# Narrower mask products in the second layer, and the expert weights' loading and splitting placed earlier

**Trace summary.** One profiled execution on the slowest core, in us unless ns is written; L12 is line 12 of the kernel. 1 busy time (PEld: TensorE's weight loads), 2 busy tenths in 40 slices (PEclk: granted clock), 3 DMA queues, 4 the chain that ended last, 5 costly groups with the idle time before them and its releaser, 6 DMA issues.

```text
span 1544.1 us, 28943 instructions
## 1 busy us (share of the span) xinstructions
PE 1323.9 (86%) x9511; PEld 1067.9 (69%) x9512; DVE 882.9 (57%) x3145; ACT 552.5 (36%) x997; POOL 378.3 (24%) x537
## 2 busy tenths in 40 slices
PE   0577799999999999999899999865279999999994
PEld 0465678777777777777777777654158888888883
DVE  4246577777777777777776776734823333333331
ACT  1133244444444444444444444323422222222221
POOL 6001012122122122123122222211213333333332
PEclk9799899999999999999999999967579999999997
DMA  3331524524524524534444433223442222322224
GB/s 124 83 98 50 145 82 117 161 66 131 159 64 128 161 71 121 158 82 120 120 120 120 117 97 104 76 53 113 180 144 48 48 48 49 52 50 48 48 48 130
DMA packets 73863, 151.92 MB, mean 98 GB/s; under 512 B 12299, under 2 KB 51900, under 8 KB 70236
## 3 DMA queue, kind: packets, MB, share of 16 engines
q1 hardware_dynamic: 60078, 131.77, 29.6%
q0 software_dynamic: 13680, 18.77, 7.1%
HBM read 96.99 MB, written 55.33 MB: 99 GB/s over the span
## 4 chain that ended last, share of the span: by engine, by line
PE 63%; DMA 11%; DVE 9%; SPq 5%; ACT 4%; issue 4%; POOL 2%; POOLq 0%; DVEq 0%; ACTq 0%
PE bank L1226 6%; PE unit L1226 6%; PE unit L1106 5%; DMA qst<-mT 4%; PE bank L1082 4%; PE bank L997 4%; PE bank L1029 4%; PE bank L1019 4%; PE unit L1241 3%; PE bank L1241 3%; ACT prob L832 3%; PE unit L1107 3%; DMA qd<-qhl 3%; PE bank L1119 3%; SPq L548 2%
## 5 line engine op out<-in xcount | busy, mean ns | idle before, releaser
L832 ACT ACTIVATE prob<-unit 128x768 f32<-128x768 f32 x256 | 207.8, 812 | 207.4 <-PE unit L1109 201.4
L1107 PE MATMUL unit<-qst,kst 128*128 128x256 f32 x512 | 201.8, 423 | 0.0
L1106 PE MATMUL unit<-mask_t,identb 128*128 128x384 bf16 x512 | 173.2, 338 | 28.4 <-DMA qst<-mT 24.1
L1466 DVE TENSOR_REDUCE mx<-unit 128x2 f32<-128x512 f32 (+1 forms) x256 | 175.4, 685 | 3.4 <-PE unit L1055 2.5
L1055 PE MATMUL unit<-kst,qst 128*128 128x256 f32 (+1 forms) x512 | 159.0, 369 | 0.0
L1054 PE MATMUL unit<-mask_s,identb 128*128 128x256 bf16 (+1 forms) x512 | 138.1, 289 | 4.7 <-DVE mx L1466 4.3
L1461 DVE COPY scls<-bank 128x2 f32<-128x2 f32 x256 | 39.8, 155 | 152.3 <-PE bank L1048 150.3
L443 POOL TENSOR_TENSOR idle<-small 128x1 f32<-128x1 f32 x159 | 30.2, 190 | 388.2 <-DMA acc<-yo,orow 169.6
L1082 PE MATMUL bank<-prob,v 128*17 128x256 f32 (+1 forms) x2048 | 110.6, 334 | 12.9 <-ACT prob L832 6.3
L765 POOL DMA_INDIRECT acc<-yo,orow x72 | 112.7, 1565 | 11.8 <-issue 2.5
L1109 PE MATMUL unit<-qst,kst 128*128 128x128 f32 x512 | 115.1, 225 | 0.0
(11 more groups left out here) (269 smaller groups left out, 2972.1 us busy)
## 6 DMA issues: line engine op xcount, KB each, us to landing
qst<-qd SPq DMA_DIRECT2D x124, 256.0 KB
qd<-qhl SPq DMA_DIRECT2D x32, 512.0 KB, 2.9
kst<-kd SPq DMA_DIRECT2D x60, 258.0 KB, 5.5
xin<-in_x SPq DMA_DIRECT2D x32, 384.0 KB, 6.7
xt<-hs SPq DMA_DIRECT2D x72, 132.0 KB, 2.1
kd<-khl SPq DMA_DIRECT2D x16, 516.0 KB, 3.9
w13l<-in_w SPq DMA_DIRECT2D x8, 1024.0 KB, 12.9
kst<-kd SPq DMA_DIRECT2D x64, 64.5 KB, 3.0
```

Source lines behind the costliest of these rows:

```text
L832: act.activation(prob[p % 4][:], unit[1][:, :, 0:TC], ACT.Exp).then_inc(sem("exp"), 1)
L1106: pe.matmul(o[:, 0:TC], identb[:], mask_t[:, a], start=True, stop=False)
L1107: pe.matmul(o[:, 0:2 * P], kst[held][:, key_place(n, a), 2:P + 2], qst[held][:, n], start=False, stop=False)
L1466: dve.tensor_reduce(z.mx[:, 1, heads], far[:, :, skip:KC], AX.X, ALU.max).then_inc(sem("max"), 1)
```

**Timings so far.**

- median of 3 runs: 1545.49 us (1543.42 to 1546.62)
- the profiled execution: its time, its span: 1546.01 us, 1544.1 us
- mean granted clock of TensorE: 0.951
- TensorE matmul busy: 1323.9 us (86%), 9511 instructions
- TensorE weight load busy: 1067.9 us (69%), 9512 instructions
- VectorE, ScalarE, GpSimd busy: 882.9, 552.5, 378.3 us
- chain that ended last, by engine: TensorE 63%, DMA 11%, VectorE 9%, the SyncE queue 5%, ScalarE 4%
- mask product of `scores_T` (L1106): 512 times, mean 338 ns
- mask product of `scores`, far part (L1054): 512 times, mean 289 ns

**Task.**

```python
# layer 1: windowed causal attention (128 back), 16 heads of 16
allowed = (j <= i) & (i - j < WINDOW)
scores = jnp.where(allowed[None, None], scores, NEG_INF)
# layer 2: causal attention, 16 query heads, 4 key/value heads
causal = jnp.tril(jnp.ones((S, S), dtype=bool))
scores = jnp.where(causal[None, None], scores, jnp.finfo(scores.dtype).min)
probs = jax.nn.softmax(scores, axis=-1)
# experts: the two best of 8 for every token
g = jax.nn.silu(h @ w1.T) * (h @ w3.T)
out = out + jnp.einsum('tf,hf->th', g, w2[e]) * wfull[:, e:e + 1]
```

**Patch.** In layer 2 the far part of `scores` and all of `scores_T` write the mask only over the blocks that lie on the diagonal; where a block without mask stands beside one with it, their product is made in two instructions. Layer 1's instructions stay the same. The loads of `w13` go out during the last attention turn, and half of `w2` after the last outputs; two of the eight low parts (experts 1 and 3) are computed by GpSimd from a scaled copy that ScalarE writes in addition, and expert 0 is split in the last turn. Several buffers change places in SBUF so that the weights find room.

```diff
@@ the lists of steps
-                     9: ["rank"], 10: ["drank", "scatter"], 11: ["weights"]}
+                     9: ["rank"], 10: ["drank", "scatter"]}
+        LAST_WEIGHTS = {0: ["lnm"], 1: ["load0"], 2: ["load1"], 5: ["load2"], 6: ["load3"], 9: ["load4"], 10: ["load5"], 11: ["load6"],
+                        12: ["load7", "split0"], 14: ["rest0"]}
...
-                + run(None, (1, 1, 1), None, [(1, 0, LAST_BACK)])
-                + [(1, 1, x) for x in ("pv31", "o2", "split0", "n2", "tr_o2", "split1", "out2", "split2", "sum3", "split3", "xn", "tr_x",
-                                       "split4", "lgt", "split5", "choose", "rank", "drank", "scatter", "split6", "split7")])
+                + run(None, (1, 1, 1), None, [(1, 0, LAST_BACK), (1, 1, LAST_WEIGHTS)])
+                + [(1, 1, x) for x in ("pv31", "o2", "split1", "split2", "w2_first", "n2", "rest1", "tr_o2", "rest2", "split3", "split4",
+                                       "out2", "sum3", "rest3", "rest4", "split5", "xn", "tr_x", "rest5", "split6", "split7", "rest6",
+                                       "lgt", "choose", "rank", "drank", "scatter")])
@@ SyncE's queue
-            def weights(i, s):
-
-                sp.wait_ge(sem("bands"), 1)
+            def weight_scales(i, s):
                 sp.dma_start(lnm[:], ln2).then_inc(sem("lnm"), 16)
-                sp.wait_ge(sem("scat0"), 64 * ITERS + 16)
-                sp.wait_ge(sem("res_saved0"), 16 * ITERS + 1)
-                for e in range(NE):
-                    if e == NE // 2:
-                        sp.wait_ge(sem("st"), 2 * B * PAIRS)
-                    sp.dma_start(w13l[:, e].bitcast(F32), w13[:, :, e]).then_inc(sem(f"w13_{e}"), 16)
+
+            def weights(e):
+                sp.wait_ge(sem("st"), (2 * B - 1) * PAIRS)
+                sp.dma_start(w13l[:, e].bitcast(F32), w13[:, :, e]).then_inc(sem(f"w13_{e}"), 16)
+
+            def down_weights(i, s):
+                sp.wait_ge(*written(i, s, "o2b"))
+                sp.dma_start(w2s[:, 0:FT // 2], w2[:, 0:FT // 2]).then_inc(sem("w2"), 16)
...
-            sp.dma_start(w2s[:], w2).then_inc(sem("w2"), 16)
+            sp.dma_start(w2s[:, FT // 2:], w2[:, FT // 2:]).then_inc(sem("w2"), 16)
@@ GpSimd
+            def weights_low(e):
+                for k in range(KT):
+                    pool.wait_ge(sem("w13_scaled"), KT * (e // 2) + k + 1)
+                    pool.tensor_tensor(w13l[:, e, k], w13l[:, e, k].bitcast(F32), w13h[:, e, k].bitcast(F32), ALU.subtract)                        .then_inc(sem("w13_split"), 1)
@@ ScalarE, weights_high
-                act.wait_ge(sem("st"), (2 * B - 1) * PAIRS)
+                act.wait_ge(sem("st"), (2 * B - (e == 0)) * PAIRS)
+                if e == NE - 2:
+                    act.wait_ge(sem("scat0"), 64 * ITERS + 16)
+                    act.wait_ge(sem("res_saved0"), 16 * ITERS + 1)
                 for k in range(KT):
                     act.activation(w13h[:, e, k], w13l[:, e, k].bitcast(F32), ACT.Copy, scale=lnm[:, k:k + 1])\
                         .then_inc(sem("w13_high"), 1)
+                    if e in (1, 3):
+                        act.activation(w13l[:, e, k].bitcast(F32), w13l[:, e, k].bitcast(F32), ACT.Copy, scale=lnm[:, k:k + 1])\
+                            .then_inc(sem("w13_scaled"), 1)
@@ TensorE, scores
-                    pe.matmul(bank[u][:, skip:KC], identb[:], mask_s[:, a, QC + skip:SC], start=True, stop=False)
-                    ins = pe.matmul(bank[u][:, skip:KC], qst[held][:, n, P:2 * P], kst[held][:, key_place(n, a), skip:KC],
+                    masked = (skip, QC)[a]
+                    pe.matmul(bank[u][:, masked:KC], identb[:], mask_s[:, a, QC + masked:SC], start=True, stop=False)
+                    if a == 1:
+                        pe.matmul(bank[u][:, 0:masked], qst[held][:, n, P:2 * P], kst[held][:, key_place(n, a), 0:masked],
+                                  start=False, stop=False)
+                    ins = pe.matmul(bank[u][:, masked:KC], qst[held][:, n, P:2 * P], kst[held][:, key_place(n, a), masked:KC],
                                     start=False, stop=True)
@@ TensorE, scores_T
-                    pe.matmul(o[:, 0:TC], identb[:], mask_t[:, a], start=True, stop=False)
-                    pe.matmul(o[:, 0:2 * P], kst[held][:, key_place(n, a), 2:P + 2], qst[held][:, n],
-                              start=False, stop=False)
+                    blocks = slice(0, 3, 1 + a)
+                    pe.matmul(o[:, 0:TC].rearrange("p (b c) -> p b c", b=3)[:, blocks], identb[:],
+                              mask_t[:, a].rearrange("p (b c) -> p b c", b=3)[:, blocks], start=True, stop=False)
+                    for b in range(0, 2, 2 - a):
+                        width = (2 * P, P)[a]
+                        pe.matmul(o[:, b * P:b * P + width], kst[held][:, key_place(n, a), 2:P + 2],
+                                  qst[held][:, n, b * P:b * P + width], start=False, stop=False)
@@ VectorE
-            for e in range(NE - 2):
-                share[f"split{e}"] = lambda i, s, e=e: weights_low(e)
+            for e in (0, 2, 4, 5, 6):
+                share[f"rest{e}"] = lambda i, s, e=e: weights_low(e)
...
-            for e in (NE - 2, NE - 1):
-                weights_low(e)
+            weights_low(NE - 1)
```

More of the change, by code:

```diff
@@ L38 @@
 MT += MT % 2
-GAP = 1488
+GAP = 1920
 EPAIRS = (MT - 4) // 2
@@ L127, in vit_tower @@
         cls_res = sb(root, "cls_res", [P, D])
+        lnm = sb(root, "lnm", [P, KT])
         unit = [root.enter_context(nc.psum_tensor(f"unit{n}", [P, 2, 512], F32)) for n in range(2)]
@@ L134, in vit_tower @@
         A = ExitStack()
-        shift = sb(A, "shift", [P, 3, P])
+        shift = sb(A, "shift", [P, 4, P])
         prefix = sb(A, "prefix", [P, 2, P], BF16)
@@ L150, in vit_tower @@
         w_gate = sb(A, "w_gate", [P, KT, NE])
-        vc = [sb(A, f"vc{a}", [P, NH, HD + 1]) for a in range(2)]
+        vc = [None, sb(A, "vc1", [P, NH, HD + 1])]
         class Slot:
@@ L208, in vit_tower @@
             if s == 0:
-                late(z)
-            if s == 0:
                 qst = [sb(A, "qst0", [P, NH, 2 * P], F32R)]
                 kst = [sb(A, "kst0", [P, NH, KC], F32R)]
+                late(z)
         qst.append(sb(A, "qst1", [P, NH, 2 * P], F32R))
         kst.append(sb(A, "kst1", [P, NKV, KC], F32R))
+        vc[0] = sb(A, "vc0", [P, NH, HD + 1])
         gray_raw = sb(A, "gray_raw", [P, NT, HW + 2])
@@ L220, in vit_tower @@
         tmpf = sb(A, "tmpf", [P, NT, D])
-        mT = [sb(A, f"mT{n}", [8, 2 * P]) for n in range(2)]
+        mT = [shift[0:8, 2 * n:2 * n + 2].rearrange("p a b -> p (a b)") for n in range(2)]
         ra = sb(A, "ra", [P, 4, NT * 20 * 8])
@@ L224, in vit_tower @@
         rot_rows = sb(A, "rot", [P, NT, 20 * HD])
-        late(slots[1])
         prob = [sb(A, f"prob{n}", [P, 2, TC]) for n in range(4)]
         stage = sb(A, "stage", [P, 1024])
+        late(slots[1])
         band_raw = qkv_rows[:].rearrange("p t h d -> p (t h d)").rearrange("p (f x c) -> p f x c", f=2, x=3)
@@ L236, in vit_tower @@
         M = ExitStack()
-        lnm = sb(M, "lnm", [P, KT])
+        sb(M, "maxima", [P, 4, P])
         nt = sb(M, "nt", [P, NE])
@@ L260, in vit_tower @@
         sb(M, "gap", [P, GAP])
+        w13h = sb(M, "w13h", [P, NE, KT, 2 * FFN], F32R)
         w13l = sb(M, "w13l", [P, NE, KT, 2 * FFN], F32R)
-        w13h = sb(M, "w13h", [P, NE, KT, 2 * FFN], F32R)
         w2s = sb(M, "w2s", [P, FT, NE, D])
@@ L492, in load @@
                     sp.dma_start(z.xin[:, t], src).then_inc(sem(f"xin{s}"), 16)
-            for dst, src in ((shift[:], c_shift),
+            for dst, src in ((shift[:, 0:3], c_shift),
                              (taps[:], scharr.rearrange("f o y x -> o (f y x)").partition_broadcast(P)
@@ L590, in residual @@
                     .then_inc(sem(f"res_saved{s}"), 16)
-            def weights(i, s):
-                sp.wait_ge(sem("bands"), 1)
+            def weight_scales(i, s):
                 sp.dma_start(lnm[:], ln2).then_inc(sem("lnm"), 16)
-                sp.wait_ge(sem("scat0"), 64 * ITERS + 16)
-                sp.wait_ge(sem("res_saved0"), 16 * ITERS + 1)
-                for e in range(NE):
-                    if e == NE // 2:
-                        sp.wait_ge(sem("st"), 2 * B * PAIRS)
-                    sp.dma_start(w13l[:, e].bitcast(F32), w13[:, :, e]).then_inc(sem(f"w13_{e}"), 16)
+            def weights(e):
[4 more added lines that the diff above has]
+                sp.dma_start(w2s[:, 0:FT // 2], w2[:, 0:FT // 2]).then_inc(sem("w2"), 16)
             turned_maxima = {f"mt{n}{a}": lambda i, s, a=a, n=n: maxrows(i, s, a, n)
                              for a in range(2) for n in range(QUADS)}
-            go_through(sp, {"weights": weights, "load": load, "gray_l": halo, "xn": residual,
+            go_through(sp, {"lnm": weight_scales, "w2_first": down_weights, "load": load,
```

(9 more changed lines are left out.)

**After the run.** New time over old: 1.0081, so slower.

The changed kernel took 1557.4 us (median of 5 runs, 1556.42 to 1563.05) against 1545.49 us before (5 runs, 1543.42 to 1549.26): a ratio of 1.0081, 95% interval 1.006 to 1.0101. It is slower by about 12 us.

The account below looks back on a forecast made before the run. It took the kernel as bound by TensorE in the body and by a chain of loads, splits and VectorE steps in the tail. Sum: 1545.5 + 3 - 12.5 = 1536 us, range 1521 to 1546.

Parts of the forecast that it names:

- masks and products cost 0.03 us more a head, some 8 us on TensorE, +3 us in the sum: Body, layer 2: far groups 0.01 and turned groups 0.02 us longer for each of 256 heads, from badly covered weight loads.
- that discount: Body: waits absorb part of some 8 us more on TensorE, so +3 us was taken, with possible misjudgement included.
- the change takes 130 mask columns from the far group and 128 from the turned one: Body, layer 2: narrower masks take 0.11 us of columns from a head, but put short products in a row.
- the tail gains about 13 us, less one or two in the last turn: Tail: earlier weights, moved splits and earlier w2 gain about 13 us; loads beside the maxima's small transfers may take some back.
- VectorE's wait of 13.87 us for the first split: Tail: VectorE waits for the weights' late DMA; with the weights there, the last outputs start about 6 us sooner.
- TensorE's wait for `w2`: Tail: half of w2 lands earlier, so the roughly 4 us that TensorE still waits of its 12.30 us load go.
- The one or two us for the last turn: Last attention turn: loads beside the maxima's small transfers may take one or two us back from the tail's gain.
- the term for the moved splits: Tail: two expert splits to GpSimd, one into the turn, 2.48 us each on VectorE; less ScalarE's copies, net 3 to 4 us.
- the strongest way to slower: Whole kernel: added instructions expose full loads and weights' loads hold up the last turn, +20 against -12, 1553 us; slower 0.09.

**Why the prediction was wrong.**

**The main cause of the measured outcome.** Layer 2's narrower masks made the kernel slower, because the split products beside them expose loads of TensorE's weights. For each head TensorE works through a far group (`scores`: mask and products of the far columns) and a turned group (`scores_T`: mask and products); a group's cost is the distance from its start to the next one's. A load of a 128x128 f32 block takes about 0.107 us and is hidden only as long as the product ahead of it streams; 128 columns stream in about 0.053 us (with the products split, narrowing the turned mask from 384 to 256 columns took its group from 0.453 us to 0.402). With only the masks and products changed, the kernel took 1568.5 us against 1551.11 (ratio 1.0127), and its far and turned groups 0.298 and 0.402 us a head against 0.247 and 0.349. That the load is what costs was shown by adding three short products to the far group: 0.583 us a head when each loaded 128 columns, 0.477 when each loaded 64 with the same streams, and 1619.87 against 1592.96 us. The moved loads and splits gave part of it back: with them alone the kernel took 1540.6 us against 1551.11. The Trainium skill, page "TensorE: Matmul & The Clock Gate", section "LDWEIGHTS (loading the stationary operand)", gives a load as its columns divided by 1.2, in ns; by that page 128 columns are an estimate of 107 ns. The runs agree: 0.106 us for two half loads.

**Step: masks and products cost 0.03 us more a head, some 8 us on TensorE, +3 us in the sum.** This step failed, and it turned the sign. The mechanism was the right one, a second short product that doesn't cover the next load, but the load was put at 0.09 us, read from the excess of the near group (a 260-column mask and two products of 130), where one load alone is exposed. It is 0.107, and the changed groups expose it two times each. Part of the miss is the reading: one distance of 0.28 us was taken for that group, and the mean of 103 of them in the kernel before is 0.293. By the forecast's own working that is a load of 0.10 us, and the change comes to about 0.07 us a head, some 18 us, instead of 0.03 and 8. Measured, the far group came to 0.30 us (0.26 was said) and the turned one to 0.40 (0.37 was said): 0.105 us a head, 27 us on TensorE. By the last maxima 20.3 us of it had reached the path. Then the sum took 3 us for a term that it had itself worked out as 8; that discount had no row behind it, and the body's stretches in which TensorE waits absorbed only about a quarter.

**Step: the change takes 130 mask columns from the far group and 128 from the turned one.** The forecast's own sum already let the narrow far mask stand at the price of the load behind it, 0.09 us, and not at its stream, so it expected some 0.02 us from the 130 columns. They save nothing. With the products split and the masks at full width the far group took 0.297 us, with narrow masks 0.299; the longer mask had been covering the load behind it. Only the turned group gives its 128 columns back (0.453 to 0.402 us).

**Step: the tail gains about 13 us, less one or two in the last turn.** Right in direction and about in size. With the tail's part alone the kernel took 1540.6 us against 1551.11, 9 us less (6 to 12); the 12.5 us that the forecast's sum took lies at the edge. Its parts: VectorE's wait of 13.87 us for the first split went, and the last sums were taken 7.6 us sooner after they were copied out (6 was said). TensorE's wait for `w2` went, 4.64 us (4 was said). The one or two us for the last turn came true in size, as from the last maxima to the last copied sums it took 17.22 us against 15.07. Their cause was put down to transfers, and none stands in the chain there; TensorE's granted clock was 0.53 in that stretch against 0.73, its busy time 13.69 us against 11.55, and what kept the clock down stays open. But the term for the moved splits, a net 3 to 4 us from less work on VectorE, failed: from the taking of the last sums to the first expert product the changed kernel took 48.2 us against 46.4, so 1.8 us more. While GpSimd computes its two low parts, VectorE's steps stretch: the chain of waits of the changed kernel has

```profile
1095.85 4.24 DVE tmp L1524 x2
...
1108.53 4.48 DVE w13l L1689 x2
1113.01 2.62 DVE row L1623 x2
```

and in the kernel before, where GpSimd has no splits, the same steps took 0.76, 2.47 and 0.61 us. The first of them ran there at 1080.31 us beside DMA traffic of 399 GB/s (448 in the changed kernel), so the traffic isn't what stretches it; nor do the changed places in SBUF, as in the changed kernel the same instruction took 0.76 us at 1064.11 us, without GpSimd beside it. GpSimd's timeline covers just these stretches:

```profile
1094.96 4.84 POOL L746 TENSOR_TENSOR w13l<-w13l,w13h 128x1024 fp32r<-128x1024 f32 x2 [6.04 <-ACT w13l L887]
...
1109.09 6.11 POOL L746 TENSOR_TENSOR w13l<-w13l,w13h 128x1024 fp32r<-128x1024 f32 x2
```

Moving two splits took 2 x 2.48 = 5.0 us from VectorE and stretched its other work by 3.47 + 2.09 + 2.08 = 7.6 us (4.23, 4.56 and 2.69 us in its timeline, less what they took before). The Trainium skill, page "SBUF — State Buffer", section "Who interferes with whom", says that a VectorE instruction with two SBUF inputs contends with a GpSimd instruction that reads SBUF, and that the pair of ports they share is an exclusive lock. The product of `osum` and `rden` (two inputs from SBUF) agrees, as it took 4.23 us instead of 0.76. That the splits cost more on GpSimd than they save is read from these traces, as VectorE time; the tail with all splits on VectorE wasn't run.

**Step: the strongest way to slower, every added instruction exposing a full load and the last turn held up, 1553 us.** Its first half is what happened, and it alone cost the 20.3 us that had been the price of both halves, so that 1553 us came near 1557.4 in part by luck. Of its second half some 2 us in the last turn are all there is. Given 0.09 for slower, it was put too low: the near group's mean of 0.293 us already put a short f32 product at 0.10 us.

**What to carry to other kernels.**

On TensorE, count a group of short products as a chain in which each costs the longer of its own stream and the next load, as a working rule from the groups measured here: for 128x128 f32 blocks that put a floor of about 0.107 us under a product of 128 columns, twice its stream. Before trimming columns, ask whether they cover a load; before splitting a product, look for an order that needs no split, as here: with the products whole and the narrow mask behind them, the kernel took 1544.38 us against 1551.11 (ratio 0.9944, against 1.0127 with the split). That order together with the moved loads wasn't run. And when work goes to GpSimd, look at what VectorE does in the same stretch before counting it as free.

**What the runs showed of the hardware that was not expected.**

- A mask of 258 columns and one of 128, ahead of a short f32 product, take the same time from group to group (0.297 and 0.299 us).
- Counting for each product the longer of its stream and the load behind it, the groups of the kernel before and of the changed one stand 0.02 to 0.03 us above the sum: 0.247 against 0.215 us (258 and 258 columns), 0.293 against 0.27 (the near group: 260, 130 and 130), 0.299 against 0.268 (128, 130 and 128), 0.402 against 0.374 (256 and three of 128). With three added products it is about 0.05 (0.583 against 0.536, 0.477 against 0.428). What this excess is stays open.
- The profile's own records don't show the price of a load: those of 128x128 f32 blocks last 203 ns in the mean and overlap one another. The 0.107 us come from the distances between groups.
- Two VectorE products of 128x256 took 4.23 us while GpSimd worked on SBUF and 0.76 us while it did not.
